# Edge-count matmuls in passes over two PSUM banks, sigmoids written to two others, query copies one to a slot

### What is the reference?

```python
# layer 0: relational sum, residual, layer norm
for r in range(8):
    msg += where(edge_type == r, x[src] @ rel_emb[r], 0)
x = layernorm(x + segment_sum(msg * edge_weight, dst))
# layer 1: attention by a sigmoid of both ends, GRU, batch norm, residual, layer norm
att = sigmoid(x[src] @ W_att[:128] + x[dst] @ W_att[128:] + b_att)
agg = segment_sum((x[src] @ W_msg + b_msg) * att, dst)
h   = GRU(input=agg, state=x)
x   = layernorm(x + batchnorm(h))
```

### Which lines change?

- The sigmoids of a unit are written to PSUM, to banks 3 and 4 in turn (banks 1 to 4 in turn once the last counts are copied), and not to the `factors` buffer in SBUF. VectorE reads them there and writes `factors`, now 4 slots and not 5. A sigmoid waits for the VectorE product two units earlier, not for TensorE's product five earlier.
- The count matmuls of a group run in 4 passes, one for each bank's worth of blocks, two matmuls a slot over 16 slots, starting at slot 6; they use banks 1 and 2 in turn, and each pass is copied 2 slots after it ends. The one-hots for counts have 12 slots and not 8, and are made in the group's own slots 0 to 7, interleaved with those for sums; their words come by a transfer of their own.
- The copies of the queries, 5 in each of 3 slots before, are one to a slot; units of a new panel open 10 places later, and the last triple of groups is related one turn later.

```diff
-FACTORS = 5
+FACTORS = 4
...
 ADD_LAG = 2
+DENSE_BEGIN = 0
+HOT_SLOTS = 12
+HOT_LEAD = 6
+COPY_LAG = 2
+
+
 UNIT_SLOTS = (0, 3, 5, 8, 11, 13)
-DENSE_BEGIN = 0
+
+
+def count_schedule():
+    return [HOT_LEAD + SLOTS * g for g in range(GROUPS)]
 
 CHUNK = 448
...
-    return min(TRIPLE * t + TRIPLE, GROUPS + 1)
+    return min(TRIPLE * t + TRIPLE, GROUPS + 2)
...
-    panel_at = [(block_turn(panel_block(k)) + 2) * SLOTS for k in range(PANELS)]
+    panel_at = [(block_turn(panel_block(k)) + 2) * SLOTS + 10 for k in range(PANELS)]
...
-        SUM_BANK, COUNT_BANK, UNIT_BANK, MISC_BANK = 0, 1, 5, 7
+        SUM_BANK, COUNT_BANK, SIGMOID_BANK, UNIT_BANK, MISC_BANK = 0, 1, 3, 5, 7
...
         load_at = {}
+        count_place = count_schedule()
+        hot_at, count_at, copy_at, store_at, hot_words_at, count_end = {}, {}, {}, {}, {}, []
+        for n, begin in enumerate(count_place):
+            for t in range(group_tiles(n)):
+                hot_at.setdefault(max(begin - HOT_LEAD + t, 0), []).append((n, t))
+            for c in range(BANKS):
+                for t in range(group_tiles(n)):
+                    place = begin + (c * TILES + t) * SLOTS // (BANKS * TILES)
+                    count_at.setdefault(place, []).append((n, c, t))
+                copy_at[place + COPY_LAG] = (n, c)
+            count_end.append(place + COPY_LAG + 1)
+            store_at[count_end[n]] = n
+            if n % 2 == 0 and n >= 2 and WORD_SLOTS <= n // 2 + 3 < PAIRS:
+                hot_words_at[begin - HOT_LEAD] = n // 2 + 3
+
+        late = count_end[-1] + 1
+        sigmoid_bank = [SIGMOID_BANK + u % 2 if place < late else COUNT_BANK + u % 4
+                        for u, (place, item, b) in enumerate(units)]
+
+        def last_of(banks, n):
+
+            return max([m for m in range(max(n - 8, 0), n) if banks[m] == banks[n]], default=None)
         for item in items:
-            earliest = (item.panel * PANEL + panel_groups(item.panel) + 1) * SLOTS
+            earliest = count_end[item.panel * PANEL + panel_groups(item.panel) - 1] + 1
             if item.index >= 3:
                 before = items[item.index - 3]
                 earliest = max(earliest, units[before.unit + before.blocks - 1][0] + FACTOR_LAG + 1)
...
-                            load_words(g // 2 + 3)
+                            load_select_words(g // 2 + 3)
+                        if g * SLOTS + s in hot_words_at:
+                            load_hot_words(hot_words_at[g * SLOTS + s])
...
-                        if s == 15 and g < GROUPS:
-                            store_counts(g)
+                        if g * SLOTS + s in store_at:
+                            store_counts(store_at[g * SLOTS + s])
-                sp.wait_ge(hot_used, TOTAL_TILES)
+                sp.wait_ge(counts_made, GROUPS * BANKS)
...
                 def copy_counts(g, c):
-                    if c == 0:
-                        act.wait_ge(hot_used, g * TILES + group_tiles(g))
-                        if g >= 2:
-                            act.wait_ge(counts_stored[g % 2], 16 * (g // 2))
+                    act.wait_ge(counts_made, g * BANKS + c + 1)
+                    if c == 0 and g >= 2:
+                        act.wait_ge(counts_stored[g % 2], 16 * (g // 2))
                     cols = slice(c * BANK_COLS, c * BANK_COLS + bank_width(c))
-                    nc.scalar.activation(counts_out[:, g % 2, cols], psum[:, COUNT_BANK + c, 0:bank_width(c)],
+                    nc.scalar.activation(counts_out[:, g % 2, cols], psum[:, COUNT_BANK + c % 2, 0:bank_width(c)],
                                          ACT.Copy).then_inc(counts_copied, 1)
 
...
-                def copy_queries(k, first, end):
-                    step = MISC["queries", k]
-                    act.wait_ge(misc_made, step + 1)
-                    for i in range(first, min(end, panel_groups(k))):
-                        g = k * PANEL + i
-                        low = act.value_load(base_row[0:1, g:g + 1], min_val=max(0, STEP_NODES * g - LOW_SLACK),
-                                             max_val=min(NODES - 1, STEP_NODES * g + HIGH_SLACK))
-                        last = nc.scalar.activation(query_w[:, g * WINDOW:(g + 1) * WINDOW],
-                                                    psum[:, MISC_BANK, bass.ds(low - panel_low(k), WINDOW)], ACT.Copy)
-                    if first < panel_groups(k) <= end:
+                def copy_query(k, i):
+                    if i >= panel_groups(k):
+                        return
+                    g = k * PANEL + i
+                    act.wait_ge(misc_made, MISC["queries", k] + 1)
+                    low = act.value_load(base_row[0:1, g:g + 1], min_val=max(0, STEP_NODES * g - LOW_SLACK),
+                                         max_val=min(NODES - 1, STEP_NODES * g + HIGH_SLACK))
+                    last = nc.scalar.activation(query_w[:, g * WINDOW:(g + 1) * WINDOW],
+                                                psum[:, MISC_BANK, bass.ds(low - panel_low(k), WINDOW)], ACT.Copy)
+                    if i == panel_groups(k) - 1:
                         last.then_inc(misc_read, 1)
 
...
                     k = item.panel
                     act.wait_ge(misc_read, MISC["queries", k] + 1)
                     act.wait_ge(misc_read, MISC["messages", b] + 1)
-                    if u >= FACTORS:
-                        act.wait_ge(factors_used, u - FACTORS + 1)
-                    nc.scalar.activation(factors[:, u % FACTORS, 0:panel_groups(k) * WINDOW], query_w[:, panel_cols(k)],
+                    before = last_of(sigmoid_bank, u)
+                    if before is not None:
+                        act.wait_ge(factors_made, before + 1)
+                    if units[u][0] >= late:
+                        act.wait_ge(counts_copied, GROUPS * BANKS)
+                    nc.scalar.activation(psum[:, sigmoid_bank[u], 0:panel_groups(k) * WINDOW], query_w[:, panel_cols(k)],
                                          ACT.Sigmoid, bias=messages[:, b * MSG + FEAT:(b + 1) * MSG])\
                       .then_inc(sigmoids_made, 1)
...
-                        if s in (8, 10, 12, 14) and g < GROUPS:
-                            copy_counts(g, (s - 8) // 2)
+                        if g * SLOTS + s in copy_at:
+                            copy_counts(*copy_at[g * SLOTS + s])
-                        if s in (13, 14, 15) and TURN_BLOCK.get(g - 1) in BLOCK_PANEL:
-                            copy_queries(BLOCK_PANEL[TURN_BLOCK[g - 1]], 5 * (s - 13), 5 * (s - 12))
+                        if s >= 13 and TURN_BLOCK.get(g - 1) in BLOCK_PANEL:
+                            copy_query(BLOCK_PANEL[TURN_BLOCK[g - 1]], s - 13)
+                        if s < 10 and TURN_BLOCK.get(g - 2) in BLOCK_PANEL:
+                            copy_query(BLOCK_PANEL[TURN_BLOCK[g - 2]], s + 3)
...
-                def count_tile(g, t):
-                    pe.wait_ge(hot_made, g * TILES + t + 1)
-                    for c in range(BANKS):
-                        if t == 0 and g > 0:
-                            pe.wait_ge(counts_copied, BANKS * (g - 1) + c + 1)
-                        blocks = min(BANK_BLOCKS, BLOCKS - c * BANK_BLOCKS)
-                        to = psum[:, COUNT_BANK + c, 0:BANK_COLS].rearrange("p (h w) -> p h w", h=BANK_BLOCKS)
-                        width = TILE_WIDTH[t]
-                        keys = slice(c * BANK_BLOCKS * width, (c * BANK_BLOCKS + blocks) * width)
-                        last = nc.tensor.matmul(
-                            to[:, 0:blocks, TILE_START[t]:TILE_START[t] + width], lo_hot[:, t, :],
-                            key_hot[:, t, keys].rearrange("p (h w) -> p h w", h=blocks),
-                            start=(t == 0), stop=(t == group_tiles(g) - 1), skip_group_check=True)
-                    last.then_inc(hot_used, 1)
+                def count_tile(g, c, t):
+
+                    blocks = min(BANK_BLOCKS, BLOCKS - c * BANK_BLOCKS)
+                    to = psum[:, COUNT_BANK + c % 2, 0:BANK_COLS].rearrange("p (h w) -> p h w", h=BANK_BLOCKS)
+                    slot = (g * TILES + t) % HOT_SLOTS
+                    width = TILE_WIDTH[t]
+                    keys = slice(c * BANK_BLOCKS * width, (c * BANK_BLOCKS + blocks) * width)
+                    if t == 0 and g * BANKS + c >= 2:
+                        pe.wait_ge(counts_copied, g * BANKS + c - 1)
+                    if c == 0:
+                        pe.wait_ge(hot_made, g * TILES + t + 1)
+                    last = nc.tensor.matmul(
+                        to[:, 0:blocks, TILE_START[t]:TILE_START[t] + width], lo_hot[:, slot, :],
+                        key_hot[:, slot, keys].rearrange("p (h w) -> p h w", h=blocks),
+                        start=(t == 0), stop=(t == group_tiles(g) - 1), skip_group_check=True)
+                    if t == group_tiles(g) - 1:
+                        last.then_inc(counts_made, 1)
+                    elif c == BANKS - 1:
```

(96 more changed lines are left out.)

### Where does the old version spend its time?

One profiled execution on the slowest core, in us unless ns is written; L12 is line 12 of the kernel. 1 busy time (PEld: TensorE's weight loads), 2 busy tenths in 40 slices (PEclk: granted clock), 3 DMA queues, 4 the chain that ended last, 5 costly groups with the idle time before them and its releaser, 6 DMA issues.

```text
span 2458.4 us, 41915 instructions
## 1 busy us (share of the span) xinstructions
PE 1993.2 (81%) x13511; PEld 1521.7 (62%) x13511; DVE 1928.9 (78%) x6602; ACT 1186.6 (48%) x2424; POOL 1631.7 (66%) x1621
## 2 busy tenths in 40 slices
PE   2767667677687878788798989889899898989996
PEld 2666666666566666666666666666666665645555
DVE  6866666667686878787698898989899898967766
ACT  2322323233343535354364655555565666668645
POOL 4777777777777777777777777777777777700000
PEclk9887788888898989898899999999999999999998
DMA  5534433434344444545455565655656556545401
GB/s 115 160 100 111 115 109 107 117 105 135 105 129 129 125 138 129 136 130 146 122 136 160 139 165 148 154 157 150 173 147 178 153 147 170 166 107 134 114 1 53
DMA packets 397222, 320.48 MB, mean 130 GB/s; under 512 B 233917, under 2 KB 344209, under 8 KB 396374
## 3 DMA queue, kind: packets, MB, share of 16 engines
q1 hardware_dynamic: 341526, 209.33, 30.0%
q0 software_dynamic: 51584, 105.75, 17.2%
q10 hardware_dynamic: 3892, 2.71, 0.5%
HBM read 214.17 MB, written 103.47 MB: 129 GB/s over the span
## 4 chain that ended last, share of the span: by engine, by line
POOL 35%; PE 26%; issue 14%; DVE 13%; ACT 6%; ACTq 3%; DMA 1%; POOLq 0%; DVEq 0%; SPq 0%
POOL space L672 35%; PE psum L1028 12%; PE psum L956 4%; DVE factors L1319 4%; DVE space L1299 3%; PE psum L972 2%; DVE space L1300 2%; PE psum L986 2%; ACTq L764 2%; DVE space L1292 2%; ACT factors L778 2%; PE psum L1132 1%; DVE wide L1331 1%; ACT wide L766 1%; PE psum L1069 1%
## 5 line engine op out<-in xcount | busy, mean ns | idle before, releaser
L672 POOL DMA_INDIRECT space<-in_x,index x1612 | 1630.2, 1011 | 520.1 <-issue 482.7
L1028 PE MATMUL psum<-factors,messages 128*128 128x481 f32 (+1 forms) x1568 | 775.6, 591 | 70.9 <-DVE factors L1319 66.9
L972 PEld LDWEIGHTS psum<-space 128*128 128x128 f32 x3224 | 497.4, 221 | 405.1 <-DMA space<-in_x,index 259.9
L972 PE MATMUL psum<-space 128*128 128x112 f32 (+4 forms) x3224 | 521.1, 307 | 242.8 <-DMA space<-in_x,index 236.8
L956 PEld LDWEIGHTS psum<-space 128*128 128x128 f16 x6448 | 529.9, 108 | 227.6 <-issue 153.0
L956 PE MATMUL psum<-space 128*128 128x182 f16 (+9 forms) x6448 | 606.9, 250 | 43.2 <-ACT space L747 37.5
L747 ACT ACTIVATE space<-psum 128x481 f16<-128x481 f32 (+1 forms) x808 | 414.9, 549 | 463.5 <-PE psum L956 463.5
L1299 DVE TENSOR_SCALAR space<-key_iota,words 128x686 f16<-128x686 f16 (+4 forms) x1548 | 593.2, 383 | 53.8 <-PE psum L956 52.0
L1319 DVE TENSOR_TENSOR factors<-factors,counts_in 128x481 f32<-128x481 f32 (+1 forms) x784 | 490.6, 637 | 179.9 <-ACT factors L778 178.8
L778 ACT ACTIVATE factors<-wide,messages 128x481 f32<-128x481 f32 (+1 forms) x784 | 512.0, 680 | 18.3 <-PE psum L1028 12.4
L1292 DVE TENSOR_SCALAR space<-iota,words 128x112 f32<-128x112 f32 (+4 forms) x1548 | 468.5, 354 | 56.9 <-PE psum L972 51.5
(11 more groups left out here) (152 smaller groups left out, 897.5 us busy)
## 6 DMA issues: line engine op xcount, KB each, us to landing
count_table<-space SPq DMA_DIRECT2D x202, 453.2 KB
counts_in<-count_table SPq DMA_DIRECT2D x50, 841.8 KB
space<-in_x,index POOLq DMA_INDIRECT x1612
counts_in<-count_table SPq DMA_DIRECT2D x68, 360.8 KB
counts_in<-count_table SPq DMA_DIRECT2D x20, 481.0 KB
counts_in<-count_table SPq DMA_DIRECT2D x12, 601.2 KB
counts_in<-count_table SPq DMA_DIRECT2D x5, 721.5 KB
counts_in<-count_table SPq DMA_DIRECT2D x7, 453.2 KB
```

What stands on the lines that cost most here:

```text
L672: pool.indirect_dma_start(out=gathered[:, s, t, :], out_offset=None, in_=x, in_offset=bass.IndirectOffsetOnAxis(ap=index[:, tile:tile + 1] ...
L972: nc.tensor.matmul(to[:, :, TILE_START[t]:TILE_START[t] + width], gathered[:, s, t, :], select[:, n % SELECT_SLOTS, 0:RELS * width].rearra ...
L1028: nc.tensor.matmul(psum[:, UNIT_BANK + item.index % 2, 0:n], messages[:, b * MSG:b * MSG + FEAT], factors[:, u % FACTORS, 0:n], start=(b = ...
```

### What were the times without the change?

| what | value |
|---|---|
| median of three runs | 2465.73 us (2465.47 to 2465.8) |
| the profiled execution: its own time / span | 2460.15 us / 2458.4 us |
| TensorE busy / VectorE busy | 1993.2 us (81%) / 1928.9 us (78%) |
| ScalarE busy / GpSimd busy | 1186.6 us (48%) / 1631.7 us (66%) |
| last gather ends | about 2153 us |
| last product of a unit ends | about 2310 us |

### What did the forecast say?

It took GpSimd's gathers to bound the kernel until about 2150 us, then TensorE's products of units, then merge and gates. Shorter gathers, coupling, tail and last triple gave 2465.7 - 7 + 3 - 4 + 1 = about 2459 us, range 2432 to 2488.

### Did it help?

Slower: a run takes 2.5% more time than it did.

The changed kernel takes 2525.93 us (2515.72 to 2539.59, four runs) against 2465.6 us: the ratio is 1.0249 (1.0186 to 1.0311). It is 60 us slower, clear of its interval, and outside the range of the prediction; whether it is more than 2% slower the interval leaves open. The four executions lie in two pairs, near 2516 and near 2538 us. The profiled one took 2539.59 us, its span is 2537.8 us; it is the longest of the four, so the two profiles lie 79.4 us apart.

What follows compares the result with a forecast made beforehand.

Steps and rivals of the forecast that it cites:

- The step that failed: In the sweep until about 2150 us, GpSimd's gathers set the pace; the change shortens nothing that GpSimd waits for.
- The term that it put at 3 us: In the sweep, sigmoids at most two ahead of VectorE, with VectorE and PE each 91% busy: 3 us lost.
- The strongest way to slower: Tighter ring couples ScalarE, VectorE and PE; late groups exceed 10.6 us, 0.3 us over on the last 80: 2490 us.
- The product from PSUM shortens the gathers beside it: Later half of the sweep: the factor product causes half the gathers' growth, about 0.015 us each, so 5 to 10 us gained.
- VectorE itself gains nothing from the operand in PSUM: VectorE's factor product in the sweep: an add beside it, also from PSUM, has the same length, so no gain.
- Spread query copies and more banks in the tail: In the tail, copies spread over slots and four banks once counts are done return 3 to 5 us.
- The last triple of groups related a turn later: In the tail, the last triple comes a turn later but other units fill in: no loss, perhaps 1 us.

### Why the prediction failed

**The main cause.** The change made the one-hots for counts in slots 0 to 7 of a group's own turn, where the compares for sums already were. VectorE then had 24 compares in half of a turn and few operations in the other half. TensorE's heavy half was the other one, slots 8 to 15: the sums were there, and the passes brought half of the count matmuls there too. From the first to the last matmul of a group's sums it now took 7.2 us of a turn of 11.9 us in the mean (1500 to 2050 us), 4.3 us of 10.7 us before. TensorE, which needed the eighth one-hot two slots after VectorE made it, stood for VectorE; half a turn later VectorE, with adds two slots behind their products, stood for TensorE. From about 1300 us, when the dense units have filled both engines, this made the turn longer than eight gathers: GpSimd waited 126.7 us for sums over the run, 8.2 us before. With the one-hots and the passes moved together by 8 slots, so that VectorE's heavy half lay where TensorE's was, the kernel took 2397.05 us in place of 2525.93 us, and GpSimd waited 12.5 us for sums. The lead of the last one-hot over TensorE, 8 slots before the change and 2 after it, was 2 there as well, so the short lead alone does not cost the time. Of the 126 us that GpSimd took less, 102 us were waits; in the other 23.5 us the gathers themselves were shorter. With only the adds 4 slots later the changed kernel took 2476.4 us, which shows the second wait of the pair. No run spread the one-hots and left TensorE's count matmuls in slots 0 to 7, so what the passes alone add to the loss stays open.

**The step that failed: GpSimd sets the pace until about 2150 us, and the change makes it wait no more than before, but for 3 us of tighter coupling.** The pace of the kernel before was read rightly. What failed was the conclusion that it would stay so. The prediction saw VectorE and TensorE each 91% busy from 1600 to 2150 us, which is a slack of 9% for both, and took 3 us for a tighter coupling. It looked for that coupling in the ring of sigmoids only. It never added up the work by half turn: VectorE had 8 compares in slots 0 to 7 and 16 in slots 8 to 15 before, and all 24 in slots 0 to 7 after; TensorE had 32 count matmuls in slots 0 to 7 before, and 16 in each half after. The term that it put at 3 us was worth about 129 us, the difference that 8 slots made, and it turned the sign.

**The strongest way to slower, that the ring of sigmoids, two deep and not five, couples the engines: 2490 us.** The outcome was of this shape, a late turn longer than its gathers, but with another cause and more of it. With the sigmoids back in SBUF and five deep the changed kernel got slower still, 2546.09 us. The two-deep ring may cost something: in SBUF, with one-hots and passes 8 slots later, two deep (with one more wait for ScalarE) has a ratio of 1.0001 (0.9984 to 1.0018) and five deep 0.9948 (0.9929 to 0.9967), about 13 us, where the prediction had 3. No row shows where, as the two profiled executions took 2456.72 and 2457.32 us.

**The product from PSUM shortens the gathers beside it, 5 to 10 us.** The mechanism was right and its size was off. The prediction assumed the mechanism, though, from no row in which a product held a gather. In the changed kernel a gather means 990 ns against 1011 ns, 33.6 us in all. With the one-hots and passes 8 slots later, and the product's operand in PSUM or in SBUF (with one more wait for ScalarE), it is 976 against 1015 ns, 62.4 us of gathers and 69 us of time. The prediction read the effect off the growth of the mean gather from 0.995 to 1.025 us and gave the product half of it; the 0.995 us already had part of the effect in them, against 0.94 us for most single gathers. The rows that had the size were on the timeline of the kernel before, such as a gather of 1.47 us that starts together with a product:

```profile
1859.96 0.65 DVE L1319 TENSOR_TENSOR factors<-factors,counts_in 128x481 f32<-128x481 f32 x1
1859.96 1.47 POOL L672 DMA_INDIRECT space<-in_x,index  x1 [0.30 <-PE psum L972]
```

The page "SBUF — State Buffer" of the Trainium skill, section "SBUF: two separate sides", says that a VectorE operation with two SBUF inputs that starts first takes the port pair shared with GpSimd for its whole length, against a GpSimd operation that reads SBUF. The trace agrees, with 1.41 and 1.47 us beside such a product and 0.94 us beside one from PSUM.

**VectorE itself gains nothing from the operand in PSUM.** That held: 637 ns a product before and after.

**Spread query copies and more banks in the tail, 3 to 5 us.** With one-hots and passes 8 slots later, bunching the copies again made the kernel 27 us slower, 2423.83 against 2397.05 us, some 20 us of it in the tail; in the changed kernel itself this was not tried, nor were the banks alone. So the sign fits and the size was too small. The prediction had the 5.8 us that TensorE waited ahead of a relate and the 21.3 us that VectorE waited for sigmoids, and gave back only a few of them. The rows of the kernel with bunched copies have one hole in which VectorE stood 6.38 us for a sigmoid and TensorE 5.93 us for its factor.

**The last triple of groups related a turn later, 1 us.** This was not tried alone. Between the last gather and the end of the span the kernel before took 305.7 us, the changed one 316.8 us, and the one with one-hots and passes 8 slots later 303.0 us with the triple as late. So the later triple by itself does not explain the 11 us; its own part stays open.

### What carries over to other kernels?

When work moves between slots of a static schedule, add up each engine's durations by half or quarter turn and lay them beside the leads, in slots, at which the other engines need the results and at which it needs theirs. Two engines with leads of two slots in both directions, one heavy in one half of the turn and the other in the other half, lose time to each other though neither is full; here moving the one-hots by half a turn was worth more than the rest of the change. Where gathers issued by GpSimd set the pace, look at the longest single gathers and at what VectorE was running when they began.

### What did the runs show of the hardware?

A gather on GpSimd takes 0.94 us while VectorE is idle. When it starts inside a VectorE product of two SBUF operands it ends 0.81 us after that product, up to 1.47 us in the rows shown; beside the same product with one operand in PSUM it keeps 0.94 us. The product takes 0.65 us either way, so the whole gain is on the other engine, 39 ns a gather in the mean of 1612.

The product is not the only operation that holds a gather. The compares that make the wide one-hots for counts (L1360, f16, all in SBUF) do it too, here in the changed kernel:

```profile
1890.67 0.40 DVE L1360 TENSOR_SCALAR space<-key_iota,hot_words 128x686 f16<-128x686 f16 x1
1890.87 1.07 POOL L717 DMA_INDIRECT space<-in_x,index  x1 [0.30 <-issue]
```

The gather ends 0.87 us after the compare. Added up over the timeline, the gathers that met such a compare took 62 us more than 0.94 us each in the changed kernel, and 37 us more with the one-hots moved by 8 slots; that is the size by which its gathers are shorter in all, 23.5 us.

TensorE's clock made some stalls dearer. In the changed kernel TensorE was busy for 0.82 us of the stretch from 1880 to 1882 us, the granted clock in the next 2 us was 0.50 (the 1.2 GHz level), and the product that ran into it took 1.88 us where a later one took 1.00:

```profile
1880.00:1882.00 2.00, 0.82 (x4) 0.82 (x5) 2.00 (x6) 1.19 (x3) 1.70 (x2) 0.83 0.33 65
1882.00:1884.00 2.00, 2.00 (x7) 0.88 (x7) 0.71 (x2) 1.19 (x3) 1.39 (x3) 0.50 1.03 256
```

```profile
1881.62 1.88 PE L1082 MATMUL psum<-factors,messages 128*128 128x481 f32 x2
...
1888.26 1.00 PE L1082 MATMUL psum<-factors,messages 128*128 128x481 f32 x2
```

Over 1600 to 2000 us the mean granted clock was 0.94, against 0.98 before and 1.00 with the one-hots 8 slots later. How much of the loss is the clock and how much the waits themselves was not separated.
